# Later load slots, VectorE picking the first experts, and a reordered last batch in a sandwich of attention and routed experts

## What was changed

In the start, SyncE loads x in four pieces instead of three (batches 0, 1 to 2, 3 to 5 and 6 to 15), and the last two pieces, the inner projection weights and three more constants are issued later, between the stores and stacks of the first instances; TensorE waits for the late constants at slot A2. In the tail, some small stages and their ScalarE followers move by one head. At the handover VectorE copies batch 0's two expert weights in ScalarE's place, ahead of its scaling of the second weights; an inversion of sums goes behind both; and TensorE's first up goes ahead of the last P.V. At the end GpSimd computes the last batch's inverse deviation ahead of the sum of batch 14, VectorE normalises batch 14 after the statistics of batch 15, and VectorE, not GpSimd, makes the last sum.

```diff
-            for dst, src in ((col[:, :], cols), (wp[:, 3:9, :].rearrange("p c n -> p (c n)"), w_proj[:, 3 * D:9 * D]),
-                             (wo[:, :, :], w_out.rearrange("m p n -> p m n")),
-                             (row[:, :], rows[0:1, 0:NM * 128]), (frw[:, :], ffn_rw),
-                             (rbb[:, :], rows[0:1, NM * 128:NM * 128 + NM].to_broadcast([128, NM])),
-                             (frb[:, :], ffn_rb.to_broadcast([NB, NE]))):
+            for dst, src in ((col[:, :], cols), (row[:, :], rows[0:1, 0:NM * 128]),
+                             (rbb[:, :], rows[0:1, NM * 128:NM * 128 + NM].to_broadcast([128, NM]))):
                 sp.dma_start(dst, src).then_inc(const_in, 16)
-            load_x(2, 3, NB)
...
             ones_rows(2)
+            load_x(2, 3, 6)
             store_parts(0, "A", 2)
             sp.wait_ge(shift_in[1], 16)
             stack_heads(0, "A", 2)
+            for dst, src in ((wp[:, 3:9, :].rearrange("p c n -> p (c n)"), w_proj[:, 3 * D:9 * D]),
+                             (wo[:, :, :], w_out.rearrange("m p n -> p m n")), (frw[:, :], ffn_rw),
+                             (frb[:, :], ffn_rb.to_broadcast([NB, NE]))):
+                sp.dma_start(dst, src).then_inc(late_const_in, 16)
...
             stack_heads(0, "A", 3)
+            load_x(3, 6, NB)
...
-            with pool.Fori(1, NB // 2) as g:
+            with pool.Fori(1, NB // 2 - 1) as g:
...
-            add_result(NB - 1, 1, NB // 2)
+            add_result(NB - 3, 1, NB // 2 - 1)
+            last_std(NB - 2, 0)
+            last_std(NB - 1, 1)
+            add_result(NB - 2, 0, NB // 2)
...
                 if slot[0] == "attend A2":
                     pe.wait_ge(ones_in[1], 16)
+                    pe.wait_ge(late_const_in, 16 * 4)
...
             end = TAIL_STEP
+            pe.wait_ge(s_max, 16 * len(INSTANCES))
+            up(0, 0)
             probs_v(end, "B1", 3, 3, 0)
             probs_v(end, "B1", 3, 3, 1)
-            pe.wait_ge(s_max, 16 * len(INSTANCES))
-            up(0, 0)
...
             act.wait_ge(pv, 4 * len(INSTANCES) - 2)
-            pick_experts(0, 0)
+            act.wait_ge(w1_picked, 2)
             pick_experts(1, 1)
...
-                            (8, normalise, "B1", 3, 1), (15, invert_sums, "B1", 3, 0)],
+                            (8, normalise, "B0", 3, 1)],
...
-            def finish(b, par, scale):
+            def finish(b, par, scale, norm_last=False):
...
-                if not (known(b) and b == 0):
+                if not (known(b) and b == 0) and not norm_last:
                     last_norm(b - 1, 1 - par)
...
                 add_eps(fz, base, 5, f"f{par}", EPS_OUTER)
+                if norm_last:
+                    last_norm(b - 1, 1 - par)
...
             dve.wait_ge(pv, 4 * len(INSTANCES) - 2)
+            for e in range(TOPK):
+                expert = dve.value_load(taken_i[0:1, e:e + 1], min_val=0, max_val=NE - 1)
+                dve.tensor_copy(w1s[0][:, e, :], w1[:, bass.ds(expert, 1), :].rearrange("p o f -> p (o f)")).then_inc(w1_picked, 1)
             for par in range(2):
                 scale_experts(par, par)
             end = TAIL_STEP
+            invert_sums(end, "B1", 3, 0)
             normalise(end, "B1", 3, 0)
...
             for par in range(2):
-                finish(NB - 2 + par, par, False)
+                finish(NB - 2 + par, par, False, norm_last=par == 1)
             last_norm(NB - 1, 1)
+            dve.wait_ge(fn, 2 * NB)
+            dve.wait_ge(finished, NB - 1)
+            dve.wait_ge(stored[1], 16 * (NB // 2 - 1))
+            dve.tensor_tensor(result[1][:, :], normed[1][:, :], xs[:, (NB - 1) * T:NB * T], ALU.add).then_inc(finished, 1)
```

The moves by one head, here of slot "next B0" ("first B0" and "second B0" have the like, and in "first B1" one ScalarE copy changes places):

```diff
-                (5, "project", "B1", 2, "Y"), (7, "values", "B0", 2, "Y"), (9, "context", "B1", 0, "X"), (10, "shift0", "B1", 1, "Y"),
+                (5, "project", "B1", 2, "Y"), (8, "values", "B0", 2, "Y"), (9, "context", "B1", 0, "X"), (10, "shift0", "B1", 1, "Y"),
...
-                            (8, save_v, "B0", 2), (10, save_context, "B1", 0), (10, save_heads, "B0", 1, 0), (10, save_shift, "B1", 1, 0),
-                            (11, send_shift, "B1", 1, 0), (12, scale_inner, 3), (13, route_exp, 2)],
+                            (9, save_v, "B0", 2), (10, save_heads, "B0", 1, 0), (10, save_context, "B1", 0), (11, save_shift, "B1", 1, 0),
+                            (12, send_shift, "B1", 1, 0), (12, scale_inner, 3), (13, route_exp, 2)],
```

More of the change, by code:

```diff
@@ L289, in sandwich_kernel @@
         wp_a_in = sem("wp_a_in")
-        x_in = [sem(f"x_in{i}") for i in range(3)]
+        x_in = [sem(f"x_in{i}") for i in range(4)]
+        late_const_in = sem("late_const_in")
         passed = {e: sem(f"passed_{e}") for e in ("dve", "pool", "sp")}
@@ L610, in _ @@
                 pool.memset(vext[i][:, :].rearrange("p (c d) -> p c d", d=VSTEP)[:, :, KD:KD + 1], 1.0).then_inc(pool_const, 1)
-            pool.wait_ge(const_in, 16 * 7)
+            pool.wait_ge(const_in, 16 * 3)
             pool.tensor_scalar(qbias[:, :], col[:, BQ:BQ + NM], KD ** -0.5, None, ALU.mult).then_inc(qbias_set, 1)
@@ L826, in _ @@
                     pe.wait_ge(ones_in[0], 16 * 2)
-                    pe.wait_ge(const_in, 16 * 7)
+                    pe.wait_ge(const_in, 16 * 3)
                 run_slot(0, *slot)
@@ L1009, in _ @@
                 "first B0": [(2, save_shift, "B0", 0, 1), (2, save_heads, "A", 3, 1), (3, send_shift, "B0", 0, 1),
-                            (5, save_qk, "B1", 1, 0), (5, save_qk, "B1", 1, 1), (6, save_qk, "B1", 1, 2),
-                            (8, save_v, "B0", 1), (8, scale_inner, 2), (10, save_heads, "B0", 0, 0), (10, save_shift, "B1", 0, 0),
+                            (6, save_qk, "B1", 1, 0), (6, save_qk, "B1", 1, 1), (7, save_qk, "B1", 1, 2),
+                            (8, save_v, "B0", 1), (9, scale_inner, 2), (10, save_heads, "B0", 0, 0), (10, save_shift, "B1", 0, 0),
                             (11, send_shift, "B1", 0, 0), (12, route_exp, 1)],
@@ L1014, in _ @@
                             (6, save_norm1, 2), (9, save_qk, "B0", 2, 0), (9, save_qk, "B0", 2, 1), (10, save_heads, "B1", 0, 0),
-                            (10, save_qk, "B0", 2, 2), (10, save_norm2, -1), (11, save_shift, "B0", 1, 0), (12, send_shift, "B0", 1, 0),
+                            (10, save_norm2, -1), (11, save_qk, "B0", 2, 2), (11, save_shift, "B0", 1, 0), (12, send_shift, "B0", 1, 0),
                             (14, save_context, "B0", 0)],
@@ L1026, in _ @@
                             (6, save_qk, "B1", 3, 0), (6, save_qk, "B1", 3, 1), (7, save_qk, "B1", 3, 2),
-                            (8, save_v, "B0", 3), (10, save_context, "B1", 1), (10, save_heads, "B0", 2, 0), (10, save_shift, "B1", 2, 0),
-                            (11, send_shift, "B1", 2, 0), (12, scale_inner, 4), (13, route_exp, 3)],
+                            (9, save_v, "B0", 3), (10, save_heads, "B0", 2, 0), (10, save_context, "B1", 1), (11, save_shift, "B1", 2, 0),
+                            (12, send_shift, "B1", 2, 0), (12, scale_inner, 4), (13, route_exp, 3)],
                 "second B1": [(2, save_shift, "B1", 2, 1), (2, save_heads, "B0", 2, 1), (3, send_shift, "B1", 2, 1), (4, save_v, "B1", 3),
@@ L1076, in _ @@
                 if slot[0] == "attend A2":
-                    act.wait_ge(const_in, 16 * 7)
+                    act.wait_ge(const_in, 16 * 3)
                     act.wait_ge(qbias_set, 1)
@@ L1209, in norm_x @@
                     if known(k):
-                        dve.wait_ge(x_in[(b > 0) + (b > 2)], 16)
+                        dve.wait_ge(x_in[(b > 0) + (b > 2) + (b > 5)], 16)
                     stats(xn, NX * b, 0, tile_at(xs, b), "x")
@@ L1353, in _ @@
                 "last B1": [(0, make_shift, "B1", 3, 1, 1), (0, normalise, "B0", 3, 0), (1, second_block, 2, 4), (7, invert_sums, "B0", 3, 1),
-                            (8, normalise, "B0", 3, 1), (15, invert_sums, "B1", 3, 0)],
+                            (8, normalise, "B0", 3, 1)],
                 "B0": [(0, make_shift, "B0", 0, 1, 1), (0, normalise, "A", 3, 0), (7, invert_sums, "A", 3, 1), (7, make_shift, "B1", 0, 0, 0),
```

## The program it belongs to

```python
# x: (16, 256, 128)
x = x + layernorm(attention(layernorm(x)))          # 16 heads of 8, softmax over 256 keys
x = x + layernorm(inner(layernorm(x)))

def inner(x):
    n1 = ln(x)
    mha_probs = softmax(mean(n1, axis=1) @ rw + rb)  # two attention modules, mixed for each batch
    x = x + sum over m of mha_probs[:, m] * attention_m(n1)
    n2 = ln(x)
    p = softmax(mean(n2, axis=1) @ ffn_rw + ffn_rb)  # 8 experts
    topk_p, topk_i = top_k(p, 2)                     # two experts for each batch
    h = gelu(einsum('btd,bkdf->bktf', n2, fw1[topk_i]))
    eo = einsum('bktf,bkfd->bktd', h, fw2[topk_i])
    return x + einsum('bktd,bk->btd', eo, topk_p / sum(topk_p))
```

## The kernel as it stood

| what | before |
| --- | --- |
| median of 3 runs | 837.04 us (836.8 to 837.62) |
| profiled execution, its time and its span | 837.52 us, 835.7 us |
| busy, share of the span | TensorE 94%, VectorE 84%, ScalarE 75%, GpSimd 32% |
| granted TensorE clock, mean | 0.998 of full speed |
| issue to landing of a parts store (384 KB), median of 48 | 2.8 us |
| TensorE busy, 790 to 820 us (experts) | 29.8 of 30 us |

### One profiled run, no edit

One profiled execution on the slowest core, in us unless ns is written; L12 is line 12 of the kernel. 1 busy time (PEld: TensorE's weight loads), 2 busy tenths in 40 slices (PEclk: granted clock), 3 DMA queues, 4 the chain that ended last, 5 costly groups with the idle time before them and its releaser, 6 DMA issues.

```text
span 835.7 us, 24912 instructions
## 1 busy us (share of the span) xinstructions
PE 782.8 (94%) x7652; PEld 524.7 (63%) x7652; DVE 701.0 (84%) x1855; ACT 626.7 (75%) x1388; POOL 265.3 (32%) x420
## 2 busy tenths in 40 slices
PE   4788899999999999999999999999999999998995
PEld 2455566666666666666666666666666566655884
DVE  4878899999899998989998999898896977882776
ACT  5477788787887887878788887878786777777651
POOL 5224433242433333414243332422331321100334
PEclk9999999999999999999999999999999999999999
DMA  6542423223222322223222222235522332200011
GB/s 185 102 78 57 90 82 87 78 80 88 83 80 73 89 76 80 86 70 95 70 82 83 76 89 76 77 91 134 129 73 63 80 81 74 79 3 3 26 32 44
DMA packets 59014, 65.25 MB, mean 78 GB/s; under 512 B 6475, under 2 KB 53196, under 8 KB 54540
## 3 DMA queue, kind: packets, MB, share of 16 engines
q1 hardware_dynamic: 57228, 63.74, 29.2%
q10 hardware_dynamic: 1728, 0.79, 0.4%
HBM read 42.69 MB, written 20.97 MB: 76 GB/s over the span
## 4 chain that ended last, share of the span: by engine, by line
PE 72%; issue 6%; ACT 4%; DVE 4%; POOL 2%; DVEq 1%; ACTq 1%; DMA 0%; POOLq 0%
PE o_ps L792 20%; PE e_ps L774 20%; PE s_ps L764 15%; PE miscY L710 4%; PE miscX L685 3%; PE miscY L716 2%; PE miscX L750 2%; ACT probs L893 2%; DVE rowmax L1136 1%; ACT heads_out L899 1%; PE miscX L741 1%; PE miscY L697 1%; POOL result L646 1%; POOL rsf L640 1%; ACTq L912 1%
## 5 line engine op out<-in xcount | busy, mean ns | idle before, releaser
L1136 DVE TENSOR_REDUCE rowmax<-s_ps 128x2 f32<-128x512 f32 x768 | 502.5, 680 | 76.1 <-PE s_ps L764 74.6
L893 ACT ACTIVATE probs<-e_ps 128x512 f32<-128x512 f32 x768 | 443.1, 595 | 130.7 <-PE e_ps L774 118.4
L774 PE MATMUL e_ps<-qs,ks 128*128 128x256 bf16 x1536 | 295.7, 274 | 14.3 <-ACT probs L893 9.3
L764 PE MATMUL s_ps<-ks,qs 126*128 126x256 bf16 x1536 | 295.9, 274 | 5.9 <-DVE rowmax L1136 4.3
L792 PE MATMUL o_ps<-probs,vext 128*32 128x256 f32 x3072 | 205.6, 385 | 0.7 <-ACT probs L893 0.7
L774 PEld LDWEIGHTS e_ps<-qs,ks 128*128 128x128 bf16 x1536 | 114.8, 98 | 133.3 <-ACT probs L893 67.7
L764 PEld LDWEIGHTS s_ps<-ks,qs 126*128 126x128 bf16 x1536 | 148.0, 98 | 32.8 <-DVE rowmax L1136 9.7
L792 PEld LDWEIGHTS o_ps<-probs,vext 128*32 128x32 f32 x3072 | 80.1, 109 | 74.3 <-issue 27.9
L377 POOL TENSOR_TENSOR rest<-qk,parts 128x512 f32<-128x512 f32 x47 | 54.5, 1160 | 202.3 <-ACT parts L933 202.3
L385 POOL TENSOR_TENSOR parts<-rest,parts 128x512 bf16<-128x512 f32 x47 | 54.6, 1162 | 3.8
L899 ACT ACTIVATE heads_out<-o_ps 128x256 f32<-128x256 f32 x96 | 35.4, 369 | 5.8 <-PE o_ps L792 5.7
(11 more groups left out here) (136 smaller groups left out, 838.2 us busy)
## 6 DMA issues: line engine op xcount, KB each, us to landing
part_scratch<-parts SPq DMA_DIRECT2D x48, 384.0 KB, 2.8
qs<-part_scratch SPq DMA_DIRECT2D x46, 192.0 KB
ks<-part_scratch SPq DMA_DIRECT2D x46, 192.0 KB
qs<-part_scratch SPq DMA_DIRECT2D x46, 128.0 KB
ks<-part_scratch SPq DMA_DIRECT2D x46, 128.0 KB
qs<-part_scratch SPq DMA_DIRECT2D x50, 64.0 KB
ks<-part_scratch SPq DMA_DIRECT2D x50, 64.0 KB
w<-fw SPq DMA_DIRECT2D x16, 128.0 KB, 3.0
```

What stands on the lines that cost most here:

```text
L764: last = pe.matmul(s_ps[(r + h) % 3][:, q * T:(q + 1) * T], qs[r][0:SHIFT, h, q * 128:(q + 1) * 128], ks[r][0:SHIFT, h, :], start=True, st ...
L774: last = pe.matmul(e_ps[h % 2][:, q * T:(q + 1) * T], ks[r][:, h, q * 128:(q + 1) * 128], qs[r][:, h, :], start=True, stop=True)
L893: act.activation(probs[:, h, :], e_ps[h % 2][:, :], ACT.Exp).then_inc(e_done, 1)
L1136: dve.tensor_reduce(rowmax[:, h // HALF, :, h % HALF:h % HALF + 1], s_ps[(ring3(kind, k, off) + h) % 3][:, :].rearrange("p (q n) -> p q n" ...
```

## Measured

The kernel needs nearly the same time, 0.25% more.

| kernel | median, us | range, us | runs |
| --- | --- | --- | --- |
| before | 837.0 | 836.76 to 839.36 | 14 |
| after | 839.67 | 837.98 to 840.62 | 14 |

The medians differ by 2.7 us. The ratio over all runs is 1.0025, with a 95% interval from 1.0017 to 1.0033, which is slower by about 2.1 us. The profiled execution of after took 840.13 us, its span 838.3 us, 2.6 us over the span of before.

What follows compares the result with a forecast made beforehand. TensorE was taken to bound the attention through the handover, then VectorE, GpSimd and TensorE the experts, and VectorE and GpSimd the last batches. 837.04 - 0.8 - 1.5 - 0.2 gave 834.5 us, range 833.0 to 836.4.

Steps and rivals of the forecast that it cites:

- The start: Start of the kernel: taking x out of the first stack load's way wins about nothing; late pieces have slack before their readers.
- The slower way that it named: Late pieces between stores and stacks hold up three instances by half a store each, 4.3 us: 838.8 us; slower at 0.07.
- The moves by one head: Small stages and ScalarE followers in the attention's tail: 0.2 us won, within some tenths either way.
- The handover: Attention to experts: early weight copies let the first up fill TensorE's 0.74 us idle; transpose waits for heads' copy; 0.8 us won.
- The end: Last batches: second power follows 1.3 us earlier, last sum an estimated 0.3 us shorter on VectorE; 1.5 us won.

## Afterwards

### Why the prediction was wrong

Main cause: the late loads of x and of the constants go over the DMA engines ahead of the shift rows, 8 KB of negated maxima that ScalarE's queue carries from SBUF to SBUF and that TensorE waits for at the head of each instance. With the late loads alone added to the kernel before, it took 843.75 us against 837.37 us; with them taken out of the change, 833.69 us. With the last of them, batches 6 to 15 of x, issued when the shift rows of its stretch had landed, the whole change took 835.51 us and not 839.67. Point by point:

- **The start, counted as about zero.** The prediction looked at the first store (2.85 us to its reader before, 2.82 us after), found that x was not in its way, and said that the late pieces have slack before their readers. Both hold, as no wait in the start ends with the landing of a late piece, and neither was the question. The step that failed is the last one: it asked who reads the moved bytes, and not whose transfers stand behind them on the same 16 DMA engines. TensorE's waits for the shift rows ahead of the first three instances (0, 1 and 2) grew from 2.28, 0.27 and 0.28 us to 2.82, 2.03 and 3.38 us, and the distance from ScalarE's copy of the rows to TensorE's first score shifted by them from 7.70, 4.22 and 4.16 us to 8.36, 5.98 and 7.26 us, 5.5 us together. The start ended 6.9 us later in the profiled executions. Ahead of instances 1 and 2 the late loads were issued 3.0 and 2.4 us before the rows. Ahead of instance 0 the load was issued 0.1 us after the rows' issue began, and how much of that step is the load's and how much the clock's was not separated.
- **The slower way that it named.** It gave 838.8 us, at a chance of 0.07 for slower, for late pieces that hold up stores and stacks by half a store for each of three instances, 4.3 us. The place was right; what was held was not a store or a stack but the 8 KB of shift rows on ScalarE's queue, and the cost was 6.0 to 6.4 us (833.69 to 839.67, and 837.37 to 843.75 us). The chance was far too small: the prediction priced 2.3 MB of moved loads by their readers alone.
- **The clock.** The prediction had no term for it. Behind the three stalls the granted clock fell, in windows of 2 us, to 0.50 to 0.52, half of full speed, 1.2 of 2.4 GHz; with idle products that kept TensorE busy through most of the stalls the clock stayed at 1.00 and about 2 us came back (837.66 us). The Trainium skill, "TensorE: Matmul & The Clock Gate", section "What's actually happening", tells of a gate that passes half of the clock pulses when the array has been idle; the windows behind the stalls agree.
- **The moves by one head, counted as 0.2 us.** In the attention's tail the kernel after won 1.76 us on the kernel before (from 6.93 us behind at the loop's end to 5.17 us at the tail's last copy of shift rows), in the first slots above all: 0.74 us by the tail's first such copy, 0.16 by the second, 0.52 two further on. With the late loads alone the tail won 0.2 us, so most of it goes with the moves, though no run made them alone. The direction was right, the size off by eight to nine times: the prediction read no row of these slots.
- **The handover, counted as 0.8 us.** Measured at the first down product of the experts, 0.79 us (from 5.17 to 4.38 us behind). VectorE had copied both weights before TensorE was free, and the transpose waits for the heads' copy 0.51 us, as forecast.
- **The end, counted as 1.5 us.** Measured 1.28 us (from 3.86 us behind at batch 13's inverse deviation, GpSimd's power, to 2.58 us at the last sum). The power of batch 15 came 1.1 us earlier (1.3 forecast), and the last sum took 0.43 us on VectorE against 0.72 us on GpSimd; the last norm, beside GpSimd's sum, took 0.92 us and not 0.60. Another 0.52 us was won between the first down product and batch 13; its cause stays open.

Without the late loads the change would have been faster by 3.7 us, more than the 2.5 us forecast. The single step on the loads outweighed the rest.

### What to carry to other kernels

A load that is moved away from its own reader's deadline has to be priced by what is issued behind it: list the small transfers that an engine waits for in that stretch, and put bulk behind them, not ahead. Here one wait ahead of the load (batches 6 to 15 of x issued when the shift rows had landed) took the kernel from 839.67 to 835.51 us with the same bytes moved. And a stall of TensorE costs more than its length where the granted clock falls behind it, so read the clock by windows beside the waits.

### What the hardware showed that was not expected

- Two queues on the same DMA engines did not take turns here: for 4.4 us SyncE's queue moved 1.12 MB and ScalarE's queue no packet, though its 8 KB had been issued 0.8 us ahead of that stretch. With the load behind them, all 18 packets of the 8 KB moved from 1.1 to 1.6 us after their issue, so at most some 0.8 us of the 4.4 us is the usual delay (an estimate from these two traces). The Trainium skill, "DMA: Bandwidth & Descriptors", section "Queues, rings and completion order", says that an engine goes round between the queues that have work, packet by packet; by that rule the 8 KB would have passed early in the load, and instance 2 would have been held little. The trace differs, and it decides; whether the 18 packets already stood in their queue by then, it does not show. The same page, section "Issuing engines are not separate DMA queues", says that transfers from all issuing engines run on the same 16 DMA engines and interleave; that ScalarE's 8 KB waited for SyncE's load agrees with the first, and in these 4.4 us nothing interleaved.
- The clock's fall differs from execution to execution: a stall of 2.28 us ahead of instance 0 left the clock at 1.00 in the profiled execution of before, and with nearly the same stall (2.26 us) the mean clock was 0.58 over 34 to 42 us in the kernel with the loads put back.
- The last norm on VectorE took 0.92 us while GpSimd made its sum (0.72 us, from 834.36), against 0.60 to 0.62 us for the norms ahead of it; no run took the two apart.
